# Six chained stages: the next stage's layer norm and weights taken into the stage before it

## The diff under test

The norm blocks n1 to n5 are gone. A helper, `NextNorm`, does the same work one tile at a time, inside the block of the stage that finishes `x`: in `l0x`, `l0a` and `l1a` the tiles 0 to 2 are done while later tiles are still worked on, and tile 3 behind the last residual; in `l0f` and `l1x`, where the tiles finish together, all four follow the last residual. One SBUF tensor, `region` (13 x 768 columns), belongs to the program and not to a stage. The large weights of the next stage are loaded into it by the stage before, on semaphores that outlive the stage. `l0f` gets its first 8 units of 13 in this way, `l1f` all 7 of a ring that had 6 units before. The splits of the first expert weights move from the norm's block into the expert block. In `l0f` and `l1x` the last residual add is done in two halves.

```diff
+class NextNorm:
+    def moments(self, dve, t, k=0):
+        stats, aggr, _ = self.core.next_work
+        if k:
+            dve.wait_ge(self.normed[0], t + 1)
+        dve.bn_stats(stats[:, t, :], (self.core.y if k else self.core.x)[:, t, :]).then_inc(self.statted[k], 1)
+        dve.wait_ge(self.statted[k], t + 1)
+        dve.bn_aggr(aggr[:, t, :], stats[:, t, :]).then_inc(self.aggred[k], 1)
+    def root(self, pool, t, k=0):
+        _, aggr, rstd = self.core.next_work
+        pool.wait_ge(self.aggred[k], t + 1)
+        pool.tensor_scalar(rstd[:, t:t + 1], aggr[:, t, 1:2], EPS, None, ALU.add).then_inc(self.eps_added[k], 1)
+        pool.wait_ge(self.eps_added[k], t + 1)
+        pool.tensor_tensor(rstd[:, t:t + 1], rstd[:, t:t + 1], self.core.minus_half[:, 0:1], ALU.pow).then_inc(self.rooted[k], 1)
+    def scale(self, dve, t, k=0):
+        _, aggr, rstd = self.core.next_work
+        x, y = self.core.x[:, t, :], self.core.y[:, t, :]
+        dve.wait_ge(self.rooted[k], t + 1)
+        dve.tensor_scalar(y, y if k else x, aggr[:, t, 0:1], rstd[:, t:t + 1], ALU.subtract, ALU.mult).then_inc(self.normed[k], 1)
+        if self.keep and k == 0:
+            dve.wait_ge(self.normed[0], t + 1)
+            dve.tensor_tensor(x, x, y, ALU.add).then_inc(self.kept_x, 1)
+    def turn(self, pe, t, ps):
+        pe.wait_ge(self.normed[self.last], t + 1)
+        for c in range(DC):
+            ins = pe.transpose(ps[:, c * P:(c + 1) * P], self.core.y[:, t, c * P:(c + 1) * P], self.core.ident[:, :])
+        ins.then_inc(self.turned, 1)
...
+class L0SelfWeights:
+    def __init__(self, core):
+        self.core, W = core, H * 64
+        self.w = core.region[:, 0:DC * 3 * W].rearrange("p (c n) -> p c n", c=DC)
...
 def stage_l0_cross(core, norm, coming, after):
...
                 for b in range(B):
...
+                    if b == 2:
+                        coming.load(sp)
...
 def stage_l0_self(core, ready, coming, after):
...
+                for u in range(coming.EARLY):
+                    coming.load_unit(sp, u)
...
+                def turn_next(t):
+                    if t >= 1:
+                        pe.wait_ge(after.taken, t)
+                    after.turn(pe, t, psA[:, 3, 0:D])
...
                     if i >= 1:
                         project_out(i - 1)
+                    if i >= 2:
+                        turn_next(i - 2)
...
                     shift(i, 1)
+                    if i >= 2:
+                        after.scale(dve, i - 2, 1)
                     divide(i, 0)
...
                     take_keys(i, 1)
+                    if more:
+                        normalise(i + 1, 1)
                     if i >= 1:
                         residual(i - 1)
-                    if more:
-                        normalise(i + 1, 1)
+                        dve.wait_ge(added, i)
+                        after.moments(dve, i - 1)
                     take_o(i, 0)
+                    if i >= 1:
+                        after.scale(dve, i - 1)
                     take_o(i, 1)
+                    if i >= 1:
+                        after.moments(dve, i - 1, 1)
+                after.scale(dve, TT - 2, 1)
                 residual(TT - 1)
                 dve.wait_ge(added, TT)
+                after.moments(dve, TT - 1)
+                after.scale(dve, TT - 1)
+                after.moments(dve, TT - 1, 1)
+                after.scale(dve, TT - 1, 1)
...
 def stage_experts(core, ready, coming, after, tag, chunks, gated, keep_top):
...
-        norm(prefetch, pool_beside=pool_beside, act_beside=act_beside, dve_beside=dve_beside)
...
+                if coming:
+                    lo_done(sp, UNITS - 1)
+                    coming.load(sp)
...
+                for half in range(2):
+                    pair = slice(2 * half, 2 * half + 2)
+                    dve.wait_ge(finished, half + 1)
+                    dve.tensor_tensor(core.x[:, pair, :], core.x[:, pair, :], psA[:, pair, :], ALU.add).then_inc(summed, 1)
+                    dve.wait_ge(summed, half + 1)
+                    for t in range(2 * half, 2 * half + 2 if after else 0):
+                        after.moments(dve, t)
...
 def stage_l1_cross(core, ready, coming, after):
...
+                for t in range(TT):
+                    after.scale(dve, t)
```

More of the change, by code:

```diff
@@ L236, in _, with __init__, load, take @@
                     ins.then_inc(pe_s.done(f"transposed{c}"), 1)
-def stage_l0_cross(core, norm):
+class NextNorm:
+    def __init__(self, core, tag, inner=None):
+        self.core = core
+        self.gamma, self.beta, self.keep = inner or (None, None, False)
+        self.last = 1 if inner else 0
+        self.loads = DC * sum(name is not None for name in (self.gamma, self.beta))
+        each = lambda name: [core.sem(f"{tag}_{name}{k}") for k in range(self.last + 1)]
+        self.statted, self.aggred, self.eps_added, self.rooted, self.normed = [each(n) for n in
+            ("statted", "aggred", "eps_added", "rooted", "normed")]
+        self.loaded, self.kept_x = core.sem(f"{tag}_loaded"), core.sem(f"{tag}_kept_x")
+        self.turned, self.taken = core.sem(f"{tag}_turned"), core.sem(f"{tag}_taken")
+    def load(self, sp):
+        for name, columns in ((self.gamma, self.core.next_gamma), (self.beta, self.core.next_beta)):
+            for c in range(DC if name else 0):
+                sp.dma_start(columns[:, c:c + 1], self.core.dram[name].rearrange("(c p o) -> c p o", p=P, o=1)[c])\
+                    .then_inc(self.loaded, 16)
+    def moments(self, dve, t, k=0):
[24 more added lines that the diff above has]
+        ins.then_inc(self.turned, 1)
+    def take(self, act, t, ps):
+        act.wait_ge(self.turned, t + 1)
+        to = self.core.yT[:, :, t * P:(t + 1) * P]
+        if self.loads and t == 0:
+            act.wait_ge(self.loaded, 16 * self.loads)
+        for c in range(DC if self.loads else 0):
+            scale = self.core.next_gamma[:, c:c + 1]
+            if self.beta:
+                ins = act.activation(to[:, c, :], ps[:, c * P:(c + 1) * P], ACT.Identity, scale=scale,
+                                     bias=self.core.next_beta[:, c:c + 1])
+            else:
+                ins = act.activation(to[:, c, :], ps[:, c * P:(c + 1) * P], ACT.Copy, scale=scale)
+        if not self.loads:
+            ins = act.activation(to, ps.rearrange("p (c n) -> p c n", n=P), ACT.Copy)
+        ins.then_inc(self.taken, 1)
+    def finish(self, eng):
+        eng.wait_ge(self.taken, TT)
+        if self.keep:
+            eng.wait_ge(self.kept_x, TT)
@@ new lines, with __init__, load_router, load_unit @@
+class ExpertWeights:
+    UN = 4
+    def __init__(self, core, tag, router, weights, chunks, gated):
+        self.core, self.router, self.weights = core, router, weights
+        self.WC = (2 if gated else 1) * DC * P + D
+        self.SUB = chunks // self.UN
+        self.SHARED = 1 if gated else 0
+        self.RING, self.EARLY = (13, 8) if gated else (7, 7)
+        self.w32 = core.region[:, 0:self.RING * self.SUB * self.WC].rearrange("p (u n) -> p u n", u=self.RING)
+        self.router_loaded = core.kept_sem(f"{tag}_router_loaded")
+        self.w_loaded = [core.kept_sem(f"{tag}_w_loaded{r}") for r in range(self.RING)]
+    def load_router(self, sp):
+        sp.dma_start(self.core.rw[:, :, :], self.core.dram[self.router].rearrange("(c p) e -> p c e", p=P))\
+            .then_inc(self.router_loaded, 16)
+    def load_unit(self, sp, u):
+        e, r = u // self.UN, u % self.UN
+        which = e - self.SHARED if e >= self.SHARED else E
+        sp.dma_start(self.w32[:, u % self.RING, :].rearrange("p (s n) -> p s n", n=self.WC),
+                     self.core.dram[self.weights][which, r * self.SUB:(r + 1) * self.SUB, :, :].rearrange("s p n -> p s n"))\
+            .then_inc(self.w_loaded[u % self.RING], 16)
@@ L242, in stage_l0_cross @@
+def stage_l0_cross(core, norm, coming, after):
     nc, d = core.nc, core.dram
@@ L375, in _ @@
                     next_chunk(1, k)
+                after.load(sp)
                 for b in range(B):
@@ L427, in _ @@
                         out_norm(t)
+                    for k in range(2):
+                        for t in at_out(g, 4 + k):
+                            after.root(pool, t, k)
                     if g == 0:
@@ L430, in _ @@
                 out_norm(TT - 1)
+                for k in range(2):
+                    after.root(pool, TT - 1, k)
             @block.tensor
@@ L527, in project_out, with turn_next @@
                     pe.matmul(psM, core.ones[0:1, :], rows[0:1, 1, :], start=False, stop=True).then_inc(misc.done(f"x{t}"), 1)
+                def turn_next(t, guards):
+                    misc_free(guards)
+                    pe.wait_ge(after.normed[1], t + 1)
+                    for c in range(DC):
+                        ins = pe.transpose(psM[:, c * P:(c + 1) * P], core.y[:, t, c * P:(c + 1) * P], core.ident[:, :])
```

(143 more changed lines are left out.)

323 lines of the change are left out of this document (189 added, 134 removed).

## The computation

```python
x = x + _L0_xattn_ref(_layernorm(x, axis=-1), ctx_768, ctx_768, ...)   # l0x, norm n0
x = x + _L0_attn_ref(_layernorm(x, axis=-1), L0_attn_gamma, ...)       # l0a, n1: second norm, gamma
x = x + _L0_ffn_ref(_layernorm(x, axis=-1), L0_ffn_ln_w, L0_ffn_ln_b, ...)  # l0f, n2: second norm, kept
x = x + _L1_xattn_ref(_layernorm(x, axis=-1), ctx_768, L1_xattn_g_x, ...)   # l1x, n3: second norm
x = x + _L1_attn_ref(_layernorm(x, axis=-1), L1_attn_Wq, ...)          # l1a, n4
x = x + _L1_ffn_ref(_layernorm(x, axis=-1), L1_ffn_gate_w, ...)        # l1f, n5
return x
```

## Where the time went without the edit

| what | value |
|---|---|
| time, median of 3 runs | 1708.2 us |
| time of the profiled execution | 1707.5 us |
| span of the profiled execution | 1705.7 us |
| mean granted TensorE clock | 0.937 |
| TensorE matmul busy | 1449.7 us, 85% |
| VectorE busy | 1071.3 us, 63% |
| ScalarE busy | 805.0 us, 47% |
| GpSimd busy | 299.0 us, 18% |

### Profiler output for the unedited kernel

The page is one execution under the profiler, slowest core; times in us unless marked ns, Lnnn a source line. Parts: engine busy times, 40 slices in busy tenths (PEclk is TensorE's granted clock), DMA queues, the critical chain, the costliest instruction groups (busy, mean ns, idle before and its releaser), DMA issues. The chain is left out here.

```text
span 1705.7 us, 41793 instructions
## 1 busy us (share of the span) xinstructions
PE 1449.7 (85%) x17005; PEld 1078.6 (63%) x17005; DVE 1071.3 (63%) x2532; ACT 805.0 (47%) x1528; POOL 299.0 (18%) x443
## 2 busy tenths in 40 slices
PE   3999999948866787689999999999999968974798
PEld 2777777734544763457677776777777535664687
DVE  4565656535557837766767666676766235567864
ACT  1666667624315524455555555555555214424521
POOL 1333333312211002011212112121111011201000
PEclk9999999967887998899999999999999889995899
DMA  2311111012106302001000010000000140006500
GB/s 80 90 48 46 49 43 46 6 54 78 26 20 230 103 2 80 17 15 31 18 15 17 16 32 17 15 18 15 18 15 2 50 147 13 13 14 202 193 2 14
DMA packets 57639, 81.59 MB, mean 48 GB/s; under 512 B 9336, under 2 KB 39100, under 8 KB 57452
## 3 DMA queue, kind: packets, MB, share of 16 engines
q1 hardware_dynamic: 57452, 78.93, 15.1%
HBM read 73.14 MB, written 0.52 MB: 43 GB/s over the span
## 5 line engine op out<-in xcount | busy, mean ns | idle before, releaser
L2636 ACT ACTIVATE y<-l1x_psS_loop 128x512 f32<-128x512 f32 (+1 forms) x208 | 124.1, 597 | 239.5 <-PE l1x_psS_loop L2580 230.6
L2681 DVE TENSOR_REDUCE l1x_tops<-l1x_psM_loop 128x4 f32<-128x512 f32 (+1 forms) x208 | 139.5, 671 | 109.3 <-PE l1x_psM_loop L2558 109.3
L2598 PE MATMUL l1x_psO_loop<-l1x_ch,l1x_el 128*128 128x193 f16 (+1 forms) x832 | 205.8, 247 | 0.0
L2594 PE MATMUL l1x_psO_loop<-l1x_ch,l1x_eh 128*128 128x193 f16 (+1 forms) x832 | 205.8, 247 | 0.0
L2596 PE MATMUL l1x_psO_loop<-l1x_cl,l1x_eh 128*128 128x192 f16 (+1 forms) x832 | 205.1, 247 | 0.0
L2688 DVE TENSOR_TENSOR l1x_el<-y,l1x_eh 128x512 f16<-128x512 f32 (+1 forms) x208 | 140.6, 679 | 40.2 <-ACT l1x_eh L2637 38.1
L2377 POOL TENSOR_SCALAR l1x_rstd<-l1x_aggr 128x1 f32<-128x1 f32 x117 | 38.5, 329 | 530.2 <-DVE l1x_aggr L2367 529.5
L2558 PE MATMUL l1x_psM_loop<-l1x_ct,l1x_qAh 128*128 128x128 f16 (+1 forms) x832 | 112.2, 217 | 19.3 <-DVE l1x_tops L2681 19.3
L2580 PE MATMUL l1x_psS_loop<-l1x_qAh,l1x_ct 128*128 128x512 f16 (+1 forms) x416 | 125.2, 383 | 3.9 <-DVEq L2740 1.8
L576 ACT ACTIVATE l0x_e<-l0x_psS,l0x_rn 128x1024 f32<-128x1024 f32 x104 | 115.7, 1113 | 25.4 <-PE l0x_psS L473 24.1
L2637 ACT ACTIVATE l1x_eh<-l1x_psS_loop 128x512 f16<-128x512 f32 (+1 forms) x208 | 123.1, 592 | 0.0
(11 more groups left out here) (498 smaller groups left out, 4194.6 us busy)
## 6 DMA issues: line engine op xcount, KB each, us to landing
l1f_w<-in_c_l_experts SPq DMA_DIRECT2D x32, 512.0 KB, 4.6
l0f_w<-in_c_l_experts SPq DMA_DIRECT2D x36, 384.0 KB, 3.8
l1x_raw<-in_c_ctx SPq DMA_DIRECT2D x9, 672.0 KB
l1x_raw<-in_c_ctx SPq DMA_DIRECT2D x9, 576.0 KB
l0x_cA<-in_c_ctxT SPq DMA_DIRECT2D x24, 192.0 KB, 2.4
l0x_cB<-in_c_ctxT SPq DMA_DIRECT2D x48, 96.0 KB, 2.6
l0x_cA<-in_c_ctxT SPq DMA_DIRECT2D x8, 256.0 KB, 2.9
l0x_cB<-in_c_ctxT SPq DMA_DIRECT2D x16, 128.0 KB, 3.1
```

The lines of the kernel that those rows point to most:

```text
L2594: pe.matmul(psO[:, o:o + VW], eh[0:keys, e, cols], ch[0:keys, s, n, 0:VW], start=first, stop=False, skip_group_check=True)
L2598: ins = pe.matmul(psO[:, o:o + VW], el[0:keys, e, cols], ch[0:keys, s, n, 0:VW], start=False, stop=(n == KT - 1), skip_group_check=True)
L2636: act.activation(e32[0:keys, c, :], ps, ACT.Exp)
L2681: dve.tensor_reduce(tops[:, 4 * c:4 * c + 4, m], bM.bank(job)[:, :].rearrange("p (g k) -> p g k", k=P)[:, :, 0:keys], AX.X, ALU.max).then_ ...
```

## Measured

Faster: a run takes 1.7% less time than it did.

The changed kernel took 1679.06 us (median of 4 runs, 1675.22 to 1681.03) against 1706.22 us before (4 runs, 1703.31 to 1708.63): 27.2 us less, a ratio of 0.9828 with a 95% interval of 0.9804 to 0.9852.

A forecast was written before the change was run, and what follows sets the result against it. TensorE is busiest, but at the five stage changes the norm's chain is hidden by nothing. 27 us won there, less about 6 for in-stage norms and 2 for splits, nets 19 less: 1689 us, range 1672 to 1702.

The forecast's parts named there:

- the sum of what is won between the stages: Five stage changes: shortened by 27 us in all, as the norm's chain there is hidden by nothing.
- The costs: Inside the stages: about 6 us for norms in l0a and l1a, about 2 for the first expert splits.
- The last stage change: From the last residual to the router's matmul of l1f: 11.4 us becomes 6.3, so 5 us less.
- The wait ahead of l1a: Change into l1a: TensorE's 5.9 us after the norm's block looks like waiting for weights; 6 us less.
- Two norms: Changes l0a into l0f and l0x into l0a, each with two norms: 8 and 6 us less.
- the stages that finish all tiles together: l0f and l1x: four single-column roots queue on GpSimd, so only 2 us less into l1x.
- What was given back: l0a and l1a: VectorE delayed by norms of tiles 0 to 2, about 6 us; first expert splits, about 2.
- The other side: Slower case: norms stall every tile of l0a and l1a, splits delay both expert stages; about 1714 us, chance 0.04.

## Looking back

### Why the prediction was right, and its gain too small

**The main cause.** The norm of the next stage left the chain between two stages, and the weights were already there when it did. Shown by doing either part alone: with the norm tile by tile and the weights loaded late the kernel took 1708.6 us, a ratio of 1.0008 to before; with the weights early and the norm in its own block it took 1700.22 us, 0.9952; with both 1679.06 us, 0.9828. The parts don't add: the norm's blocks had hidden the loads, and once the norm is gone TensorE's first matmuls wait 39.5 us for late weights in the five stages, against 11.0 us behind the handing over when they are early. With the weights early in both, moving the norm takes the five stage changes from 69.4 us to 44.1.

**Direction and size.** The prediction was 1689 us, 19 less than before, in a range of 1672 to 1702. It was 1679.06, 27.2 less than the 1706.22 measured beside it. The direction is right, and the sum of what is won between the stages is the term that was mis-sized: 27 us forecast, 35.1 measured. The costs were put at 8 us and came to 8.6. That these two agree is luck: 5.3 of the 8.6 lie in l0x, to which the prediction gave nothing, and they are net of 3.1 us by which l1x looked shorter.

**The last stage change.** It was built from a quarter of the scaling (1.0), statistics (0.5), a root (1.3), transposes (0.5) and 3 for the rest: 6.3 us, 5 less. It took 4.4. The scaling of one tile took 0.41 us, not 1.0: the 3.86 us of four tiles were not its price. GpSimd filled its tables at the same time; with the fills moved away, four tiles took 1.38 us. The root with its addition took 0.9, not 1.3, and taking out and handing over 1.75 us from the transposes' end to the router's matmul, not 3.

**The wait ahead of l1a.** The prediction read TensorE's 5.9 us there as a wait for weights. This step was wrong, although the 6 us that it put down to it were won, and more (8.1). The two weights were in SBUF some 4 us before the wait ended; the norm's block was held by SyncE, which issued 22 loads in it for 12.2 us. With 17 of them moved into l1a's own block, and the weights as late as before, the stage change fell from 15.5 to 11.3 us. That the term came out is luck: the edit took the issues out of the block together with the weights. With the weights early and the norm still in its own block the change took 10.5 us, and 7.4 with the norm moved too, so about 5 of the 8.1 are the list's and 3 the norm's, which the prediction had not counted here.

**Two norms, and the stages that finish all tiles together.** Into l0f 8 us were forecast and 10.0 won, into l0a 6 and 6.7. Into l1x only 2 were forecast, since four roots would queue on GpSimd, and 3.3 won. The queue is there, in the timeline after the change:

```profile
627.25 0.22 POOL L284 TENSOR_SCALAR next_rstd<-next_aggr 128x1 f32<-128x1 f32 x1 [109.00 <-DVE next_aggr L279]
627.55 0.57 POOL L286 TENSOR_TENSOR next_rstd<-next_rstd,minus_half 128x1 f32<-128x1 f32 x1
628.11 0.21 POOL L284 TENSOR_SCALAR next_rstd<-next_aggr 128x1 f32<-128x1 f32 x1
...
633.65 0.57 POOL L286 TENSOR_TENSOR next_rstd<-next_rstd,minus_half 128x1 f32<-128x1 f32 x1
...
634.25 0.41 DVE L292 TENSOR_SCALAR y<-y,next_aggr,next_rstd 128x256 f32<-128x256 f32 x1 [0.27 <-POOL next_rstd L286]
```

Eight roots take 7.0 us end to end, about 0.9 each, and the last scaling follows the last root. So the reason held; a root of one column took 0.57 us here, and 0.73 in two of the eight, where the prediction had 0.67.

**What was given back.** The prediction put 6 us into l0a and l1a, where tiles 0 to 2 are now normed, 2 into the expert splits, and nothing into l0x. Measured were 2.5 and 1.9 in l0a and l1a, 2.2 in l1f, and 5.3 in l0x, where tiles 0 to 2 are normed too: a term that the prediction put at nothing without a reason. Norms alone, without the early loads, made l0x's stretch between its first and last projection 3.6 us longer; the early loads alone 0.9; with l0x as before the same stretch took 232.0 to 234.1 us, so 2 to 4 us are the norms'. In l0a and l1x the differences can't be told from scatter: in three kernels that had not changed them l0a took 114.7 to 117.2 us, and l1x, where 3.1 us seemed won, 717.8 to 721.9. Nor are l1a's 1.9 us shown to be the norms': it took 145.5 and 145.7 us with its old code, 147.4 after the change, and 148.2 with the weights early and no norm in it. l1f took 154.5 and 154.7 us in the two with its old code, 155.4 with only the fills moved into it, and 156.7, 158.3 and 156.0 in the three with the splits moved into it too, so 1 to 2 us there look real, and part of it may be the fills'. In l0f the moved splits cost nothing that shows: 112.6 us before and after.

**The other side.** The way to a slower kernel was that the norms stall every tile of l0a and l1a and the splits delay both expert stages, 1714 us. The trace does not show that: l0a and l1a together grew by 4.4 us, l0f and l1f by 2.2, against 35.1 won between the stages.

### What to carry to other kernels

A block that stands between two stages hides whatever else is put in it: before it is emptied, list what it hides (loads, issues, splits, fills) and find each a new place, or the gain turns into waits for them. Moving a chain off the path and moving its company ahead have to be tried together, since either alone can measure as little or nothing. And a block ends when its slowest engine has finished its list, an engine that only issues loads included: read that list before a wait at the block's end is put down to data.

### What the runs showed of the hardware that was not expected

A VectorE instruction can take far longer beside GpSimd: in front of l1f two of the four scalings of a tile took 0.41 us each, as elsewhere, and the other two 1.35 and 1.86, and each of these ended 0.15 us after the long fill that had begun just before it. Scaling four tiles in SBUF took 1.38 us in the norms without fills, and 3.14 and 3.86 us in the two where GpSimd filled tables at the same time; with the fills moved away, 1.37 and 1.38. The Trainium skill, page "SBUF — State Buffer", section "SBUF: two separate sides", says that VectorE and GpSimd share a pair of SBUF ports as an exclusive lock, held for the whole instruction, which a VectorE operation in a two-port mode has to get. The times agree with that; that the scaling ran in such a mode is not shown by any row here.

In the list in front of l1a the time that SyncE took to issue a load did not go by its size: the 8 columns of 0.5 KB took 4.79 us, about 0.6 each, while one load of 1024 KB took 0.40 to 0.77.

On GpSimd a root of one column took 0.57 us in most of the new norms and 0.67 as the mean of 117 in l1x, and one of four columns 1.04; so four roots tile by tile cost at least 2.3 us of GpSimd where one of four columns cost 1.04.
